# Softmax sums inverted by logarithm, exponential and a Newton step, and more of the sums added by VectorE

### What is the reference?

```python
def _L0_conv_ref(x, gn_w, gn_b, qkv_w, qkv_b, proj_w, proj_b):      # x: (8, 256, 32, 32), 8 heads
    xf = x.reshape(b, c, T)                                           # T = 1024
    xn = _group_norm(xf, gn_w, gn_b)
    qkv = jnp.einsum('oc,bct->bot', qkv_w, xn) + qkv_b[None, :, None]
    q, k, v = ...                                                     # 32 channels a head
    weight = jnp.einsum('bct,bcs->bts', q * scale, k * scale)
    weight = jax.nn.softmax(weight.astype(jnp.float32), axis=-1)
    h = jnp.einsum('bts,bcs->bct', weight, v)
    h = jnp.einsum('oc,bct->bot', proj_w, h) + proj_b[None, :, None]
    return (xf + h).reshape(b, c, *spatial)
...
x = _L0_conv_ref(x, ...)
t = _to_tokens(x)
t = t + _L1_attn_ref(_ln_t(t), ...)      # attention by random features
t = t + _L1_ffn_ref(_ln_t(t), ...)       # routing of tokens to 8 experts
```

### What was edited?

The reciprocal of the sums is replaced. ScalarE takes the logarithm of bank 7 and the exponential of its negative, after the third and fourth exponential of the next unit, into `guess`, and VectorE makes one Newton step, ahead of its additions of the unit's fifth slot, instead of the reciprocal ahead of the third. In the first three units VectorE also adds the first 256 of 512 columns of the eighth key tile; TensorE then sums the exponentials only over the other 256 columns. The limit on the lengths of queries and keys, under which no maxima are taken, is lowered. In the routing part the first two instead of four loads of the last stage are issued by SyncE, and two semaphores become one.

```diff
+FIRST = 2
-SUMS = 2 * len(DVE_SUMS)
+SPLIT = 256
-SAFE_LENGTH = 50.0 / QK_SCALE
-MAIN_STEPS = 40
+SAFE_LENGTH = 30.0 / QK_SCALE
+MAIN_STEPS = 44
...
+def is_added(n):
+    u, kt = n // SLOTS, n % SLOTS // 2
+    return kt in DVE_SUMS or (kt == PE_SUM and u < UNITS - 1)
+
 def sums_past(n):
-    u, kt, s = n // SLOTS, n % SLOTS // 2, n % 2
-    before = 2 * sum(k < kt for k in DVE_SUMS)
-    return u * SUMS + before + (0 if kt == PE_SUM else s + 1)
+    last = n + 2 if n % SLOTS < 2 else n
+    return sum(is_added(i) for i in range(last + 1))
+
+SUMS = sum(is_added(i) for i in range(NS))
...
+        guess = t_tok[:, TT - 2:TT, :].rearrange("p t c -> p (t c)")
...
-                def sums(right, start, stop):
+                def sums(right, start, stop, cols=slice(0, HALF)):
                     for j in range(G):
-                        mm = pe.matmul(ps[D * j:D * j + D, 7, :], ones[:, 0:D], right(j), start=start, stop=stop,
-                                       tile_position=(0, D * j))
+                        mm = pe.matmul(ps[D * j:D * j + D, 7, cols], ones[:, 0:D], right(j)[:, cols], start=start,
+                                       stop=stop, tile_position=(0, D * j))
                     return mm
...
-                    sums(exponentials, True, False)
-                    pe.wait_ge(dacc_done, it * UNITS * SUMS + (u + 1) * SUMS)
-                    sums(lambda j: dacc[:, j, :], False, True).then_inc(den_mm, 1)
+                    added = it * SUMS + sums_past(n + 1)
+                    if u == UNITS - 1:
+                        sums(exponentials, True, False)
+                        pe.wait_ge(dacc_done, added)
+                        sums(lambda j: dacc[:, j, :], False, True).then_inc(den_mm, 1)
+                    else:
+                        sums(exponentials, True, False, slice(SPLIT, HALF))
+                        pe.wait_ge(dacc_done, added)
+                        sums(lambda j: dacc[:, j, :], False, True, slice(SPLIT, HALF))
+                        sums(lambda j: dacc[:, j, :], True, True, slice(0, SPLIT)).then_inc(den_mm, 1)
...
+                def guess_log(u):
+                    if u == 0:
+                        act.wait_ge(stored, it * STORES + STORES)
+                    act.wait_ge(den_mm, it * UNITS + u + 1)
+                    act.activation(guess, ps[:, 7, :], ACT.Ln).then_inc(guess_ln, 1)
+
+                def guess_inverse(u):
+                    act.wait_ge(guess_ln, it * UNITS + u + 1)
+                    act.activation(guess, guess, ACT.Exp, scale=-1.0).then_inc(guess_inv, 1)
+
                 for n in range(2, NS):
                     exponential(it, n)
-                    if n % SLOTS == 1 and n > SLOTS:
-                        take_values(n // SLOTS - 1)
+                    if n > SLOTS:
+                        u, slot = divmod(n, SLOTS)
+                        if slot == 1:
+                            take_values(u - 1)
+                        if slot == 2:
+                            guess_log(u - 1)
+                        if slot == 3:
+                            guess_inverse(u - 1)
+                guess_log(UNITS - 1)
+                guess_inverse(UNITS - 1)
                 take_values(UNITS - 1)
...
             def invert(it, u):
-                dve.wait_ge(den_mm, it * UNITS + u + 1)
-                main.add(dve.reciprocal(rec[:], ps[:, 7, :]))
+
+                dve.wait_ge(guess_inv, it * UNITS + u + 1)
+                main.add(dve.tensor_tensor(rec[:], ps[:, 7, :], guess, ALU.mult))
+                main.settle(it)
+                main.add(dve.scalar_tensor_tensor(rec[:], rec[:], 2.0, guess, ALU.subtract, ALU.mult))
...
-                dve.tensor_tensor(h, h, rec[:], ALU.mult).then_inc(h_done, 1)
+                dve.scalar_tensor_tensor(h, h, -1.0, rec[:], ALU.mult, ALU.mult).then_inc(h_done, 1)
...
-                    if n % SLOTS == 0 and u:
+                    if n % SLOTS == 2 and u:
+                        dve.wait_ge(den_mm, it * UNITS + u)
+                    if n % SLOTS == 4 and u:
                         invert(it, u - 1)
                     if n % SLOTS == 6 and u:
                         outputs(it, u - 1)
...
+                    elif is_added(n):
+
+                        dve.wait_ge(exp_done, it * NS + n + 1)
+                        done = it * SUMS + sums_past(n)
+                        dve.wait_ge(dacc_done, done - 2)
+                        first = dacc[:, 2 * s:2 * s + 2, 0:SPLIT]
+                        dve.tensor_tensor(first, first, probs[:, n % RING, :].rearrange(
+                            "p (j n) -> p j n", j=2)[:, :, 0:SPLIT], ALU.add).then_inc(dacc_done, 1)
...
-            for q in range(P_RING // 2):
+            for q in range(FIRST):
                 sp.dma_start(t_in[:, q], t3_rows[q]).then_inc(first_in[q], 16)
...
-            for q in range(P_RING // 2, PIECES):
+            for q in range(FIRST, PIECES):
```

More of the change, by code:

```diff
@@ L258, in images @@
         den_mm = sem("den_mm")
+        guess_ln = sem("guess_ln")
+        guess_inv = sem("guess_inv")
         pv_copied = sem("pv_copied")
@@ L825, in exponential @@
                     act.wait_ge(pv_mm, it * (NS // 2) + (n - RING) // 2 + 1)
-                    act.wait_ge(dacc_done, it * UNITS * SUMS + sums_past(n - RING))
+                    act.wait_ge(dacc_done, it * SUMS + sums_past(n - RING))
                 act.activation(probs[:, n % RING, :], two_banks(2 * (n % BANKS)), ACT.Exp,
@@ L1212, in back @@
                         dve.wait_ge(exp_done, it * NS + n + 1)
-                        done = it * UNITS * SUMS + sums_past(n)
+                        done = it * SUMS + sums_past(n)
                         if kt == 1:
@@ L1420, in routing @@
         scanned = sem("scanned")
-        shift_ready = sem("shift_ready")
-        rank_ready = sem("rank_ready")
+        ranks_act = sem("ranks_act")
         route_ready = sem("route_ready")
@@ L1434, in routing @@
         added = sem("added")
-        first_in = [sem(f"first_in{i}") for i in range(P_RING // 2)]
+        first_in = [sem(f"first_in{i}") for i in range(FIRST)]
         fin_mm = sem("fin_mm")
@@ L1450, in _ @@
             sp.dma_start(ew[:], experts.rearrange("e (k p) o -> p e k o", p=P)).then_inc(w_in, 16)
-            sp.wait_ge(rank_ready, 1)
+            sp.wait_ge(ranks_act, 2)
             sp.wait_ge(route_ready, 1)
@@ L1550, in _ @@
             for q in range(PIECES):
-                if q < P_RING // 2:
+                if q < FIRST:
                     pe.wait_ge(first_in[q], 16)
                 else:
-                    pe.wait_ge(rows_or_piece_in[q % P_RING], 16 * ((q - P_RING // 2) // P_RING) + 32)
+                    pe.wait_ge(rows_or_piece_in[q % P_RING], 16 * ((q - FIRST) // P_RING) + 32)
                 for kc in range(KC):
@@ L1572, in _ @@
             act.wait_ge(pick_mm, 2)
-            act.activation(col[:, 1:2], ps[:, 2, 0:1], ACT.Copy).then_inc(shift_ready, 1)
+            act.activation(col[:, 1:2], ps[:, 2, 0:1], ACT.Copy).then_inc(ranks_act, 1)
             act.wait_ge(scanned, 2)
-            act.wait_ge(shift_ready, 1)
-            act.activation(route[:, 0, :], mask[:, 3, :], ACT.Identity, bias=col[:, 1:2]).then_inc(rank_ready, 1)
+            act.wait_ge(ranks_act, 1)
+            act.activation(route[:, 0, :], mask[:, 3, :], ACT.Identity, bias=col[:, 1:2]).then_inc(ranks_act, 1)
             for e in range(E):
@@ L1675, in _ @@
             dve.scalar_tensor_tensor(route[:, 1, :], ps[:, 1, :], 1.0, equal, ALU.add, ALU.mult).then_inc(route_ready, 1)
-            dve.wait_ge(rank_ready, 1)
+            dve.wait_ge(ranks_act, 2)
             dve.tensor_scalar(weighted[:], ident, route[:, 0, SL - 1:SL], None, ALU.mult).then_inc(pick_ready, 1)
```

### Where does the old version spend its time?

The page is one execution under the profiler, slowest core; times in us unless marked ns, Lnnn a source line. Parts: engine busy times, 40 slices in busy tenths (PEclk is TensorE's granted clock), DMA queues, the critical chain, the costliest instruction groups (busy, mean ns, idle before and its releaser), DMA issues. The chain is left out here.

```text
span 1594.1 us, 23838 instructions
## 1 busy us (share of the span) xinstructions
PE 1346.1 (84%) x9154; PEld 768.6 (48%) x9155; DVE 1179.7 (74%) x1959; ACT 945.2 (59%) x1275; POOL 61.8 (4%) x67
## 2 busy tenths in 40 slices
PE   4998999899989999899989998999999999611234
PEld 3435653476337633764366535653476337301223
DVE  4598679966987689867986798679876985567712
ACT  2784768566855687568847684768566855302112
POOL 2000000000000000000000000000000000000341
PEclk9999999999999999999999999999999999755556
DMA  4601470057003620444024601570047003120249
GB/s 131 147 1 38 110 199 1 28 113 180 28 28 80 151 89 1 108 112 128 1 75 102 170 1 34 114 200 1 28 108 181 31 1 80 53 72 0 66 102 365
DMA packets 65572, 137.84 MB, mean 86 GB/s; under 512 B 13088, under 2 KB 35360, under 8 KB 65456
## 3 DMA queue, kind: packets, MB, share of 16 engines
q1 hardware_dynamic: 56912, 108.72, 27.0%
q0 software_dynamic: 8544, 27.56, 5.5%
HBM read 33.97 MB, written 26.77 MB: 38 GB/s over the span
## 5 line engine op out<-in xcount | busy, mean ns | idle before, releaser
L827 ACT ACTIVATE probs<-ps 128x1024 f32<-128x1024 f32 x512 | 492.6, 1035 | 64.2 <-PE ps L521 60.1
L1218 DVE TENSOR_TENSOR dacc<-dacc,probs 128x1024 f32<-128x1024 f32 x320 | 368.7, 1221 | 0.0
L521 PE MATMUL ps<-q_st,k_st 97*128 97x512 f32 x1024 | 314.6, 427 | 16.3 <-issue 9.0
L521 PEld LDWEIGHTS ps<-q_st,k_st 97*128 97x128 f32 x1024 | 171.3, 188 | 238.2 <-ACT probs L827 173.7
L555 PE MATMUL ps<-probs,v_sb 128*32 128x512 f32 x2048 | 273.0, 605 | 0.0
L1187 DVE RECIPROCAL rec<-ps 128x512 f32<-128x512 f32 x32 | 107.4, 3358 | 54.6 <-PE ps L535 54.6
L555 PEld LDWEIGHTS ps<-probs,v_sb 128*32 128x32 f32 x2048 | 44.0, 108 | 101.0 <-issue 82.2
L420 PE MATMUL ps<-xn_hi,w_hi 128*128 128x512 f32 x256 | 83.1, 406 | 8.5 <-DVE xn_lo L1119 8.3
L813 ACT ACTIVATE v_sb<-ps 128x512 f32<-128x512 f32 x64 | 38.1, 595 | 82.0 <-PE ps L428 81.4
L938 ACT ACTIVATE probs<-ps 128x512 f32<-128x512 f32 x128 | 69.1, 594 | 23.5 <-PE ps L720 23.3
L561 PE MATMUL ps<-h_sb,wp_sb 128*128 128x512 f32 x128 | 64.7, 641 | 18.5 <-DVE h_sb L1194 18.5
(11 more groups left out here) (224 smaller groups left out, 2032.7 us busy)
## 6 DMA issues: line engine op xcount, KB each, us to landing
q_st<-hi SPq DMA_DIRECT2D x256, 128.0 KB, 2.4
k_st<-hi SPq DMA_DIRECT2D x128, 128.0 KB, 2.3
q_st<-lo SPq DMA_DIRECT2D x128, 128.0 KB, 2.4
probs<-in_x POOLq DMA_DIRECT2D x8, 1024.0 KB, 5.2
k_st<-lo SPq DMA_DIRECT2D x64, 128.0 KB, 2.3
t_sb<-in_x POOLq DMA_DIRECT2D x8, 1024.0 KB, 5.2
t_rows<-t_tok SPq DMA_DIRECT2D x8, 1024.0 KB, 4.9
ln_rows<-t_sb SPq DMA_DIRECT2D x8, 1024.0 KB, 7.3
```

The lines of the kernel that those rows point to most:

```text
L521: mm = pe.matmul(ps[:, 2 * (n % BANKS) + i, :], k_st[0:STACK + 1, h, kt * P:kt * P + P], q_st[0:STACK + 1, h, half * HALF:half * HALF + HA ...
L827: act.activation(probs[:, n % RING, :], two_banks(2 * (n % BANKS)), ACT.Exp, scale=QK_SCALE).then_inc(exp_done, 1)
L1218: ins = dve.tensor_tensor(acc, acc, probs[:, n % RING, :], ALU.add)
```

### What were the times without the change?

| | |
|---|---|
| median of 3 runs | 1594.54 us (1592.51 to 1597.31) |
| the profiled execution | 1595.98 us, span 1594.1 us |
| PE, TensorE's matmuls, busy | 1346.1 us, 84% of the span |
| DVE, VectorE, busy | 1179.7 us, 74% |
| ACT, ScalarE, busy | 945.2 us, 59% |

### What did the forecast say?

VectorE's ring around each attention unit was taken as the bound, with TensorE almost level. It grows 0.7, 1.9, 1.9 and 0.7 us, less 0.5 at the image's end: 4.7 per image, 38 us slower, 1632 us, range 1613 to 1643.

### Did it help?

The kernel now needs 2.2% more time.

The kernel took 1630.6 us as the median of 4 runs (1625.87 to 1635.88), against 1595.32 us before (1592.51 to 1597.31) in the same comparison: a ratio of 1.0225, 95% interval 1.0206 to 1.0244. It is 35 us slower.

A forecast was written before the change was run, and what follows sets the result against it.

The forecast's parts named there:

- The reciprocal cost little where it stood: Border of two units: it filled time in which VectorE had nothing to add; 3.6 us where 4.57 stood before.
- The waiting for the fourth exponential: VectorE early in a new unit: about 0.4 us of waiting, because the logarithm delays that exponential.
- The half-width additions: Two additions on VectorE lengthen the ring by 1.2 us; the fourth unit has none.
- TensorE's saving: Softmax sums on TensorE: half a pass, 0.43 us, goes in three units of eight images, 10 us in all.
- The sum over the images: Attention of all images: 4.7 us more per image, times eight, 38 us slower.
- the end up to the last multiplication by the inverse: End of an image: logarithm, exponential and Newton step replace the reciprocal's 3.36 us by about 2.9, minus 0.5.

### Why was the prediction right?

The prediction had the kernel at 1632 us; 1630.6 was measured.

**Main cause.** The time of an attention unit is set by a ring: VectorE finishes its sums, TensorE makes the softmax sums and the last products, ScalarE copies and takes the next exponentials, VectorE adds. The change put 2.0 us into it in the second and third unit of an image: 18.73 us became 20.71. Before, TensorE and VectorE reached the sums together; after, TensorE stands idle for 1.50 us until VectorE's sums are finished. Undone one by one: without the half-width additions the unit took 19.50 us and the kernel was 11 us slower than before the change; with these additions alone, and the reciprocal back, the unit took 19.92 us and the kernel was 22 us slower. The two parts together make 33 of the 35 us. And with every operation kept and only the order changed, logarithm and exponential ahead of ScalarE's copy and the Newton step ahead of the unit's first additions, the kernel took 1602.9 us, 9 us more than before instead of 35: about 26 us of the loss lay in the order. With the half-width additions undone as well, it took 1594.5 us, as much as before the change.

One part of this isn't separated. In the kernel without the half-width additions ScalarE's new operations held up TensorE by 0.72 us a unit, nearly as much as the unit had grown (0.77), and TensorE and VectorE were level at the sums. There either of the two could have made the 11 us. In the three kernels that have the half-width additions TensorE waited 0.6 to 1.5 us for VectorE, so there VectorE's ring decides.

**The reciprocal cost little where it stood: right.** The prediction said that its 3.36 us filled time in which VectorE could add nothing. From finished sums to the next unit's first addition were 4.49 us with it (the prediction had 1.21 + 3.36 = 4.57; the addition starts 0.08 us before the end of the reciprocal's record); without it, and nothing in its place, still 3.66 us, idle up to ScalarE's exponential (forecast 3.6). The removal gave back 0.8 us, and the Newton step, put behind that gap, took 1.33 (forecast 1.3). VectorE's busy time fell from 1179.7 to 1149.1 us while the kernel became 35 us longer, and VectorE, busy for 71% of the span, held TensorE up in 23 units, 30.4 us in all. The Trainium skill, "Perfetto Trace Analysis", section "Identifying the Most-Contended Engine", takes VectorE's occupancy as a fair measure of how near it is to its limit; in this trace that share, which fell from 74% to 71%, does not show what VectorE cost the kernel. The Trainium skill, "Perfetto Trace Analysis", section "Optimization Strategy", asks for the gaps of the engine in question and for what ends them; that agrees with the trace, where the 3.66 us ended by ScalarE's exponential are the clue.

**The waiting for the fourth exponential: right in kind, too large.** About 0.4 us was forecast for the second addition of a unit, because the logarithm stands ahead of the exponential that it needs; the first two additions took 2.48 us from their start to the start of what follows, against 2.21 before, so 0.27 us.

**The half-width additions: right.** 1.2 us was forecast for the two of a unit, 1.29 measured, and the ring grew by 1.19 us with them alone. So 0.8 us less at the border, 0.27 + 1.33 + 1.2 us more behind it: 2.0 us, where 1.9 was forecast.

**TensorE's saving: right that it gives nothing.** Its sums over half of the columns save 0.43 us in 24 units, which could have given 10 us. With the half-width additions kept and the reciprocal put back TensorE had its shorter sums and stood idle for 1.39 us in front of VectorE's instead.

**The sum over the images: right in its terms, with some luck in the total.** Per image 4.7 us was forecast, and 4.8 measured in six of eight images. The terms, counted from one start of TensorE's multiplication of VectorE's sums by ones to the next: the first unit, from its first addition, 14.31 us before and 14.96 after (0.7 forecast), the second and third 18.73 and 20.71 (1.9 forecast), the fourth 20.95 and 21.78 (0.7 forecast), and the end up to the last multiplication by the inverse 4.52 and 3.87 (0.5 less forecast). Eight times 4.83 would be 38.6 us, but the first image lost only 0.95 and the fourth 6.3; the prediction had counted eight equal ones.

In the first image the first unit took 23.35 us before and 19.38 after, while the other three lost as much as in the later images. This unit waits for its queries, first line before, second after:

```profile
67.88 1.12 PE L521 MATMUL ps<-q_st,k_st 97*128 97x512 f32 x2 [1.67 <-DMA q_st<-lo]
```
```profile
65.07 0.70 PE L533 MATMUL ps<-q_st,k_st 97*128 97x512 f32 x2 [0.45 <-DMA q_st<-lo]
```

Before, the granted clock of TensorE was 0.51 from 68.0 to 71.4 us, right behind the longer wait: the lower of its two levels, 1.2 instead of 2.4 GHz. After, it stayed at 1.00 there. The longer work of VectorE was hidden in this unit too, as TensorE began with VectorE's sums 0.87 us after they were finished, and 0.06 us in the second image. So the first image's small loss says nothing on the change's cost: its total (81.9 to 84.3 us in all the kernels run) did not follow what the other images did. In the fourth image the granted clock was 0.50 for 3.4 us after the change and not before it. Why the wait for the queries was longer in one kernel than in the other is not shown.

**The rest of the change** was not run alone: the lower limit on lengths, the loads of the last stage and the merged semaphores. From the last multiplication in the last image to the end are 285.2 us before and after; in the other kernels, which keep that part of the change, 282.2 to 285.5, so this part varies by 3 us though its code is the same.

### What carries over to other kernels?

A slow instruction that runs while its engine could do nothing else is nearly free (here all but 0.8 of 3.36 us); replace it by faster ones and the engine waits, unless the new ones stand in the same gap. When two engines' limits are level (here 18.7 us each), what is taken from one alone gives nothing, and what is given to the other lengthens the unit: 0.43 us less on TensorE bought nothing, two half-width additions on VectorE cost 1.2 us. So take the ring of waits around a unit and add up what stands in it before shifting work by busy shares. Put an inversion's helper operations on another engine ahead of what that engine waits for anyway, not among the operations that the next unit waits for; here that took back 26 of 35 us, though no order that was tried made the kernel faster than before.
